# The end of a causal attention: order of its last scores, maximum's product and sums, and a mask selected head by head

## The chip, the cores and the metric

The kernel runs on the 8 NeuronCores of one Trainium2 chip, each with a batch element of its own and no traffic between them. The time is that of the slowest core, in microseconds on the device. Three runs of the kernel before gave 253.34, 254.01 and 254.05 us, median 254.01.

## The reference

Two transformer layers follow each other on x of 8 x 512 x 128. Cut to what matters here, the attention of the first layer:

```python
H, hd = 16, 8
Q, K, V = ...                                   # x @ W_qkv + b_qkv, split in heads
scores = jnp.einsum('bhqd,bhkd->bhqk', Q, K) / math.sqrt(hd)
scores = scores + slopes[:, None, None] * rel   # rel = key - query
scores = jnp.where(rel <= 0, scores, -jnp.inf)
attn = jax.nn.softmax(scores, axis=-1)
out = jnp.einsum('bhqk,bhkd->bqhd', attn, V).reshape(B, S, D)
return out @ W_out + b_out
```

Behind it come a mixture of 8 experts, a second attention (not causal) and a feed-forward network with fp4 quantization. x, normed and modulated, goes through each and is added to.

## The kernel before

One core computes one batch element: 512 queries (four blocks of 128) by 16 heads of 8. In the first attention ("a") the heads go by tiles s = 0 to 3 of four heads each (heads 12 to 15 are tile 3), and the sums by groups g = 0 to 3 of the same four heads. A program in Python writes out one list of tasks, `Attention.tasks` (line 77), and each engine walks through the same list and does its part of each task. So the place of a task in the list is its place in the queue of every engine at once. The engines meet through semaphores only.

The tasks that matter:

- **S s,n,i**: scores of a head, queries on the partitions (L469 on TensorE). VectorE adds the mask and takes the maximum of each row (L637).
- **MP s**: VectorE writes the maxima of the tile in two parts (L650, L652).
- **M s**: the maximum's product. TensorE transposes the negated maxima by a product with a negated identity (L473), and VectorE adds them to the queries `qs` (L656), so that the next scores come out with their maximum taken off.
- **T h,u**: transposed scores of head h, keys on the partitions (L487). u = 0 is key block 0 (512 queries), u = 1 block 1 (384 queries), u = 2 blocks 2 and 3 (256 and 128 queries, two matmuls). ScalarE takes the exponential into `a_pt` (L582). The banks that TensorE writes to are few: `transposed_bank` (lines 411 on) makes a T wait until ScalarE has emptied the bank, two tasks back, five from the second of tile 3 on.
- Behind T 4g+3,u GpSimd sets to zero what lies above the diagonal (affine_select, L692), for all four heads of the group with one instruction of 128x512 for each key block. The two blocks of u = 2 take two.
- **PV g,k**: the sum over key block k of exponentials by values, four heads side by side (L504). It waits for the count of selects in `masked`. Behind PV g,3 ScalarE copies the finished sums to `ot` (L593).
- **OT g**: `ot` is transposed back (L512), VectorE divides by the sum of the weights (L672, L674). For the last group it goes in two halves. P1 (L524) and P2 (L527) project and add to X.

In `tasks`, scores go first and what lies behind them (`behind`: T, PV and OT of the tile before) is mixed in between by a credit. At the end of the list the last maximum's product comes, and then `merge` (line 117) lays the rest of group 2 between the tasks of tile 3, two new to one old. GpSimd's part also has tasks between: before the end it multiplies the experts' third weight by a gate (L1419, 128x512 and 96x512). What follows the first attention begins with VectorE's addition to X (L680) behind P2, and the loads of the second half of the weights wait for that too.

Of the kernel before, what the change touches and what calls it, by code (L numbers as in the profile page):

```python
# [10 lines left out]
ALU = mybir.AluOpType  # L11
# [4 lines left out]
P = 128  # L16
S, D = 512, 128
TB = S // P
# [15 lines left out]
class Attention:  # L34
# [42 lines left out]
    def tasks(self, early, between):  # L77

        order, behind, credit = list(early), [], 0.0

        given, cost = 1.2, {"T": 1.0, "PV": 0.5 if self.causal else 0.8, "OT": 1.0}

        def follow():
            nonlocal credit
            credit += given
            while behind and credit >= cost[behind[0][0]]:
                credit -= cost[behind[0][0]]  # L90
                order.append(behind.pop(0))
            credit = min(credit, given)

        last = len(self.score_tiles) - 1
        for s in range(self.tiles):
            for n, tile in enumerate(self.score_tiles):
                order.append(("S", s, *tile))
                if n == 1 and s:
                    order.append(("M", s - 1))
                follow()  # L100
                if n == 2 and s:
                    behind = self.merge(behind, self.second(s - 1))
                if n == 2 and s and s + 1 < self.tiles:
                    order.append(("Q", s + 1))
                if s and s + 1 < self.tiles:
                    order += self.keys_made(s + 1, n - last // 2)
                order += between.get((s, n), [])
            order.append(("MP", s))
        order.append(("M", self.tiles - 1))
        return order + self.merge(behind, self.second(self.tiles - 1))  # L110

    def keys_made(self, s, step):

# [132 lines left out]
class Rstd:  # L246
# [15 lines left out]
    def gpsimd(self, pool, out, variance):  # L262
        self.given += 1
        pool.wait_ge(self.var_ready, self.given)
        self.nc.gpsimd.tensor_tensor(out, variance, self.power[:, 0:variance.shape[-1]], ALU.pow)\  # L265
            .then_inc(self.rstd_ready, 1)
# [86 lines left out]
class AttentionPhase:  # L353
# [41 lines left out]
    def tensor(self, pe, kind, *k):  # L395
        nc, att, sh, w, sem = self.nc, self.att, self.shared, self.w, self.sem
        ident = sh["ident"]
        qs, hT, pt, pv = sh["qs"], sh["hT"], sh["pt"], sh["pv"]
# [40 lines left out]
        if kind == "HT":  # L439
            for t in HALVES[k[0]]:  # L440
                last = nc.tensor.transpose(bank[:, t * P:(t + 1) * P], sh["hn"][:, t, :], ident[:, :])
        if kind in ("QB", "KB"):
            part = columns(k[0])
            last = nc.tensor.matmul(bank[:, part], w["wqk"][:, int(kind == "KB"), :], hT[:, part],
                                    start=True, stop=True)
        if kind in ("Q", "K"):
# [3 lines left out]
            for part in range(2):  # L450
                last = nc.tensor.matmul(bank, w["places"][rows, side, part, :], sh["parts"][rows, side, part, :],  # L451
                                        start=part == 0, stop=part == 1 and not consts)
            if consts:
                last = nc.tensor.matmul(bank, sh["consts"][:, side, 0:P], sh["consts"][:, side, P:P + S],
                                        start=False, stop=True)
        if kind == "V":
            for t in range(TB):
                last = nc.tensor.matmul(bank[:, t * D:(t + 1) * D], hT[:, t * P:(t + 1) * P], w["wv"][:, :],
                                        start=True, stop=True)
        if kind == "S":  # L460
            s, n, i = k
            self.slot("Q", s).wait_read(pe)
            h = s * att.per + i
# [11 lines left out]
        if kind == "T":  # L475
            h, u = k
            n = self.transposed(h, u)
            s = h // att.per
# [6 lines left out]
            for kb, c in att.units[u]:  # L485
                first = att.first_query(kb)
# [3 lines left out]
        if kind == "PV":  # L490
            g, kb = k
            if kb == 0:
                self.slot("V", 0).wait_read(pe)
                wait_all(pe, w["vaug_ready"])

                wait(pe, sem["ot_ready"], g)
            u, c = att.place[kb]
            if att.causal:
                pe.wait_ge(sem["masked"], TB * g + kb + 1)
            else:  # L500
                pe.wait_ge(sem["p_ready"], self.transposed(4 * g + 3, u) + 1)
            first = att.first_query(kb)
            for h in range(4):
                last = nc.tensor.matmul(pv[SPARE * h:SPARE * (h + 1), first:S], self.vaug[:, kb, 4 * g + h, :],  # L504
                                        pt[:, g % 2, h, c:c + S - first], start=kb == 0, stop=kb == TB - 1)
            if kb == TB - 1:
                last.then_inc(sem["pv_ready"], 1)
# [173 lines left out]
                                    bank.rearrange("p (t d) -> p t d", t=TB)[:, part], ALU.add).then_inc(slot.read, 1)  # L681


    def gpsimd(self, pool, kind, *k):
        if kind == "T" and self.att.causal and k[0] % 4 == 3:
            att, (h, u) = self.att, k
            g = h // 4
            pool.wait_ge(self.sem["p_ready"], self.transposed(h, u) + 1)
            for kb, c in att.units[u]:
                start = att.starts[u] + c  # L690
                p = self.shared["pt"][:, g % 2, :, start:start + P]
                self.nc.gpsimd.affine_select(p, p, [[0, 4], [1, P]], ALU.is_ge, 0.0, base=0, channel_multiplier=-1)\  # L692
                    .then_inc(self.sem["masked"], 1)
# [979 lines left out]
```

## Time and profile before

| | us |
|---|---|
| three runs, median | 254.01 (253.34 to 254.05) |
| the profiled execution | 252.82 |
| its span, slowest core (core 3) | 250.8 |
| spans of the eight cores | 248.6 to 250.8 |
| TensorE matmul busy | 222.3 (89%) |
| VectorE busy | 155.5 (62%) |
| ScalarE busy | 108.2 (43%) |
| GpSimd busy | 64.1 (26%) |

The span goes from the first to the last instruction of the core; the execution's own time has some 2 us around it. A busy share is an average over stages that wait for different things, so it doesn't tell what a stage hangs on. That is read from the chain of waits, which is followed back from the last instruction. PEclk, the granted clock of TensorE, is given as a part of full speed: 1.00 is 2.4 GHz, 0.50 is 1.2 GHz.

### The profile page before, as it was taken

Reading aid. Unit: us, or ns where it says so; the run is one execution under the profiler, and the core shown is the slowest. Engines: PE = TensorE matmul, PEld = TensorE weight load, DVE = VectorE, ACT = ScalarE, POOL = GpSimd, SP = SyncE. Lnnn points to the kernel's source line nnn. Section 1 sums busy time; section 2 is a strip of 40 time slices with the busy share of each in tenths; the row PEclk is TensorE's granted clock in tenths of the full one; section 3 lists DMA queues with packets and bytes.
Section 4 is the critical chain, followed back from the end, with each engine's and each line's share of the span. In section 5 each row is a group of like instructions: output and inputs, shape, how many; then the busy total and the mean of one; then the engine's idle time right before and its main releaser. Section 6 shows DMA issues by size and latency. Waiting matters only on the chain.

```text
span 250.8 us, 3595 instructions; the slowest of 8 cores (248.6 to 250.8 us)
## 1 busy us (share of the span) xinstructions
PE 222.3 (89%) x1178; PEld 140.4 (56%) x1178; DVE 155.5 (62%) x474; ACT 108.2 (43%) x205; POOL 64.1 (26%) x75
## 2 busy tenths in 40 slices
PE   7879398988959788899896999999989999889894
PEld 3537264655643353688685888845545457356363
DVE  1456944667850066395889747583698773526983
ACT  2547248576725431443330433206328750751340
POOL 7102702488962222431292001040000000101000
PEclk9995759999976999999999999999999997997999
DMA  5796050000000007200000000000000000000001
GB/s 125 176 314 168 13 220 1 0 3 0 3 0 3 0 20 200 77 0 3 1 0 0 3 0 0 3 0 1 0 0 4 0 3 0 0 0 3 0 0 42
DMA packets 7071, 8.69 MB, mean 35 GB/s; under 512 B 2399, under 2 KB 5407, under 8 KB 7054
## 3 DMA queue, kind: packets, MB, share of 16 engines
q1 hardware_dynamic: 6334, 7.68, 10.6%
q10 hardware_dynamic: 720, 0.79, 1.3%
q8 instruction: 10, 0.16, 0.3%
q14 instruction: 7, 0.06, 0.1%
HBM read 8.20 MB, written 0.26 MB: 34 GB/s over the span
## 4 chain that ended last, share of the span: by engine, by line
PE 62%; DVE 20%; ACT 10%; issue 4%; DMA 2%; POOL 1%; DVEq 0%; ACTq 0%
PE banks L750 10%; PE banks L487 7%; PE banks L504 7%; PE banks L767 7%; PE banks L469 6%; PE banks L222 6%; PE banks L451 4%; PE banks L520 3%; ACT a_pt L582 2%; PE banks L473 2%; ACT c_pt L582 2%; DMA X<-in_x 2%; PE banks L1564 2%; DVE maxparts L652 1%; DVE maxparts L650 1%
## 5 line engine op out<-in xcount | busy, mean ns | idle before, releaser
L222 PE MATMUL banks<-zeros_bf 128*128 128x512 bf16 x165 | 41.4, 396 | 1.4 <-POOL zeros_bf L1371 1.4
L469 PE MATMUL banks<-head_keys,qs 128*128 128x512 f32 (+2 forms) x96 | 37.5, 435 | 2.3 <-issue 1.2
L637 DVE CUSTOM_DVE_ANT_0 sums<-banks,mask 128x256 bf16<-128x256 f32 (+2 forms) x64 | 28.4, 487 | 16.3 <-PE banks L469 15.9
L487 PE MATMUL banks<-qs,head_keys 128*128 128x512 f32 (+2 forms) x96 | 33.1, 404 | 3.4 <-ACT a_pt L582 1.9
L582 ACT ACTIVATE a_pt<-banks 128x384 f32<-128x384 f32 (+1 forms) x48 | 23.8, 530 | 10.2 <-PE banks L487 9.8
L487 PEld LDWEIGHTS banks<-qs,head_keys 128*128 128x128 f32 x96 | 17.6, 208 | 18.1 <-ACT a_pt L582 8.4
L222 PEld LDWEIGHTS banks<-zeros_bf 128*128 128x128 bf16 x165 | 15.9, 101 | 20.5 <-issue 4.9
L469 PEld LDWEIGHTS banks<-head_keys,qs 128*128 128x128 f32 x96 | 18.5, 207 | 12.3 <-issue 10.2
L767 PE MATMUL banks<-w,moe_hid 128*128 128x128 f32 (+1 forms) x192 | 22.9, 276 | 2.9 <-DVE X L889 2.9
L767 PEld LDWEIGHTS banks<-w,moe_hid 128*128 128x128 f32 (+1 forms) x192 | 22.4, 191 | 4.4 <-issue 3.7
L640 DVE TENSOR_REDUCE c_negmax<-banks 128x1 f32<-128x512 f32 x32 | 20.9, 686 | 5.7 <-PE banks L469 5.6
L582 ACT ACTIVATE c_pt<-banks 128x512 f32<-128x512 f32 x32 | 17.7, 600 | 10.8 <-PE banks L487 10.4
L877 DVE TENSOR_TENSOR moe_hid<-moe_silu,banks 128x512 f32<-128x512 f32 (+1 forms) x24 | 15.8, 684 | 10.4 <-ACT moe_silu L808 7.6
L808 ACT ACTIVATE moe_silu<-banks 128x512 f32<-128x512 f32 (+1 forms) x24 | 14.1, 594 | 18.0 <-PE banks L750 15.6
L1368 POOL TENSOR_TENSOR w_low<-w_raw,w_high 128x704 fp32r<-128x704 f32 x8 | 13.4, 1683 | 32.4 <-ACT w_high L1514 32.4
L750 PE MATMUL banks<-moe_y_high,w_high 128*128 128x512 f32 (+1 forms) x48 | 19.6, 409 | 0.3 <-ACT moe_y_high L795 0.3
L750 PE MATMUL banks<-moe_y_low,w_high 128*128 128x512 f32 (+1 forms) x48 | 19.1, 397 | 0.6 <-DVE moe_y_low L842 0.6
L750 PE MATMUL banks<-moe_y_high,w_low 128*128 128x512 f32 (+1 forms) x48 | 18.9, 394 | 0.0
L692 POOL TENSOR_SCALAR_AFFINE_SELECT a_pt<-a_pt 128x512 f32<-128x512 f32 x16 | 10.0, 635 | 27.8 <-ACT a_pt L582 27.8
L265 POOL TENSOR_TENSOR f_rstd<-f_mv,power 128x2 f32<-128x2 f32 x2 | 1.5, 727 | 60.4 <-DVE f_mv L256 60.4
L672 DVE RECIPROCAL rec<-banks 128x16 f32<-128x16 f32 (+1 forms) x7 | 1.7, 241 | 20.4 <-PE banks L512 12.9
L504 PE MATMUL banks<-a_pt,a_vaug 128*32 128x512 f32 (+3 forms) x128 | 12.4, 474 | 1.0 <-POOL a_pt L692 1.0
(215 smaller groups left out, 343.6 us busy)
## 6 DMA issues: line engine op xcount, KB each, us to landing
w_raw<-in_W1T SPq DMA_DIRECT2D x2, 704.0 KB, 6.7
w_raw<-in_W2T SPq DMA_DIRECT2D x2, 704.0 KB, 9.8
w<-in_W3T SPq DMA_DIRECT2D x2, 512.0 KB, 11.7
wv_wide<-in_Wv SPq DMA_DIRECT2D x1, 512.0 KB, 4.8
bv_wide<-in_bv SPq DMA_DIRECT2D x1, 512.0 KB, 5.7
a_pt<-in_wmod ACTq DMA_DIRECT2D x1, 384.0 KB, 9.9
w<-in_W3T SPq DMA_DIRECT2D x1, 384.0 KB, 13.3
X<-in_x SPq DMA_DIRECT2D x1, 256.0 KB, 4.2
```

Of the source, the lines that this page charges most:

```text
L222: self.nc.tensor.matmul(bank[:, 0:n], self.zeros[:, 0:P], self.zeros[:, 0:n], start=True, stop=True)
L469: last = nc.tensor.matmul(bank[:, c:c + att.keys(q)], qs[:, s, q * P:(q + 1) * P], self.head_keys(h)[:, 0:att.keys(q)], start=True, stop=True)
L487: last = nc.tensor.matmul(bank[:, c:c + S - first], self.head_keys(h)[:, kb * P:(kb + 1) * P], qs[:, s, first:S], start=True, stop=True)
L504: last = nc.tensor.matmul(pv[SPARE * h:SPARE * (h + 1), first:S], self.vaug[:, kb, 4 * g + h, :], pt[:, g % 2, h, c:c + S - first], start= ...
L582: nc.scalar.activation(sh["pt"][:, g % 2, h % 4, start:start + width], self.transposed_bank(n)[0][:, 0:width], ACT.Exp)\
L637: last = nc.vector.tensor_tensor_reduce(sums, bank[:, c:c + keys], sh["mask"][:, S - keys:S], 1.0, LOWEST, ALU.add, ALU.max, top)
L640: last = nc.vector.tensor_reduce(top, bank[:, c:c + keys], AX.X, ALU.max)
L750: last = nc.tensor.matmul(out[0:CH[c], n % 3, :], weight[:, k, col:col + CH[c]], y[:, :], start=p == 0, stop=p == 2)
L767: last = nc.tensor.matmul(self.down_bank(e, t)[:, t * D:(t + 1) * D], self.hid[0:CH[c], e % 2, c, t * P:(t + 1) * P], w["w3"][0:CH[c], c, ...
L808: nc.scalar.activation(self.silu[0:CH[c], n % 3, :], self.up[0:CH[c], n % 3, :], ACT.Silu)\
L877: nc.vector.tensor_tensor(self.hid[0:CH[c], e % 2, c, :], self.silu[0:CH[c], n % 3, :], self.gate[0:CH[c], n % 3, :], ALU.mult).then_inc(s ...
L1368: nc.gpsimd.tensor_tensor(m["low"][:, :, cols], m["raw"][:, :, raw], m["high"][:, :, cols].bitcast(F32), ALU.subtract).then_inc(ready["low ...
```

## The change

The end of the causal attention's list is written out by hand in `causal_tail`. What was left of tile 2's transposed scores (T10,2 and T11,2) now stands ahead of M3; the sums of group 2, the transposition OT2 and the last scores come in a new order; and the last selection, that of key blocks 2 and 3 in heads 12 to 15, is made for each head by itself, both blocks with one instruction of 128x2x128, as soon as that head's exponential is there. `PV 3,2` and `PV 3,3` both wait for all four of them. Selects of other groups and units are as they were.

```diff
-        order.append(("M", self.tiles - 1))
-        return order + self.merge(behind, self.second(self.tiles - 1))
+        return order + (self.causal_tail(behind) if self.causal else
+                        [("M", self.tiles - 1)] + self.merge(behind, self.second(self.tiles - 1)))
+
+    def causal_tail(self, behind):
+        s, g, last = self.tiles - 1, self.groups - 1, len(self.units) - 1
+        turned = lambda u: [("T", s * self.per + i, u) for i in range(self.per)]
+        before = [task for task in behind if task[0] == "T"]
+        weigh = [task for task in behind if task[0] == "PV"]
...
+        first, middle, final = (turned(u) for u in range(last + 1))
+        return [*before, ("M", s), *first[:2], weigh[0], *first[2:], weigh[1], middle[0], weigh[2], *middle[1:3],
+                ("OT", g - 1), middle[3], *final[:2], ("PV", g, 0), *final[2:], *[("PV", g, k) for k in range(1, TB)],
+                *[("OT", g, *half) for half in self.halves(g)]]
...
-                pe.wait_ge(sem["masked"], TB * g + kb + 1)
+                by_head = self.by_head(4 * g, u)
+                pe.wait_ge(sem["masked"], TB * g + (TB // 2 + 4 if by_head else kb + 1))
...
+    def by_head(self, h, u):
+        return h >= self.att.heads - 4 and u == len(self.att.units) - 1
+
     def gpsimd(self, pool, kind, *k):
+        if kind == "T" and self.att.causal and self.by_head(*k):
+            h, u = k
+            start = self.att.starts[u]
+            p = self.shared["pt"][:, h // 4 % 2, h % 4, start:start + self.att.width(u)]\
+                .rearrange("p (k c) -> p k c", c=P)[:, 0:3:2, :]
+            pool.wait_ge(self.sem["p_ready"], self.transposed(h, u) + 1)
+            self.nc.gpsimd.affine_select(p, p, [[0, 2], [1, P]], ALU.is_ge, 0.0, base=0, channel_multiplier=-1)\
+                .then_inc(self.sem["masked"], 1)
         if kind == "T" and self.att.causal and k[0] % 4 == 3:
             att, (h, u) = self.att, k
             g = h // 4
+            if self.by_head(h, u):
+                return
```

In the list of tasks, from MP3 to the last sum, it reads so before and after:

```
before: MP3 M3 T10,2 T11,2 T12,0 T13,0 PV2,1 T14,0 T15,0 PV2,2 T12,1 T13,1 PV2,3 T14,1 T15,1 OT2
        PV3,0 T12,2 T13,2 T14,2 T15,2 PV3,1 PV3,2 PV3,3
after:  MP3 T10,2 T11,2 M3 T12,0 T13,0 PV2,1 T14,0 T15,0 PV2,2 T12,1 PV2,3 T13,1 T14,1 OT2 T15,1
        T12,2 T13,2 PV3,0 T14,2 T15,2 PV3,1 PV3,2 PV3,3
```

TensorE around M3, before, from T9,2 on (L473 is M3; the pairs of 128x256 and 128x128 at L487 are one T h,2 each):

```order
L487 MATMUL banks<-qs,head_keys 128x256
L487 MATMUL banks<-qs,head_keys 128x128
L473 MATMUL banks<-identr,maxparts 128x128 x4
L487 MATMUL banks<-qs,head_keys 128x256
L487 MATMUL banks<-qs,head_keys 128x128
L487 MATMUL banks<-qs,head_keys 128x256
L487 MATMUL banks<-qs,head_keys 128x128
L487 MATMUL banks<-qs,head_keys 128x512 x2
```

and with the change, where every line number is higher (L487 is L498, L473 is L484, L504 is L516, L512 is L524):

```order
L498 MATMUL banks<-qs,head_keys 128x256
L498 MATMUL banks<-qs,head_keys 128x128
L498 MATMUL banks<-qs,head_keys 128x256
L498 MATMUL banks<-qs,head_keys 128x128
L498 MATMUL banks<-qs,head_keys 128x256
L498 MATMUL banks<-qs,head_keys 128x128
L484 MATMUL banks<-identr,maxparts 128x128 x4
L498 MATMUL banks<-qs,head_keys 128x512 x2
```

Two transposed scores have gone from behind the product to ahead of it.

TensorE at the tail with the change, from the sum PV2,2 on (128x384 are T h,1; L516 with 128x128 is PV2,3, with 128x512 PV3,0):

```order
L516 MATMUL banks<-a_pt,a_vaug 32x256 x4
L498 MATMUL banks<-qs,head_keys 128x384
L516 MATMUL banks<-a_pt,a_vaug 32x128 x4
L498 MATMUL banks<-qs,head_keys 128x384 x2
L524 MATMUL banks<-ident,ot 128x128 x4
L498 MATMUL banks<-qs,head_keys 128x384
L498 MATMUL banks<-qs,head_keys 128x256
L498 MATMUL banks<-qs,head_keys 128x128
L498 MATMUL banks<-qs,head_keys 128x256
L498 MATMUL banks<-qs,head_keys 128x128
L516 MATMUL banks<-a_pt,a_vaug 32x512 x4
```

Before, PV2,3 stood behind two tasks of 128x384 and OT2 behind all four, and PV3,0 came ahead of all four T h,2; now one T is ahead of PV2,3, OT2 is one T earlier, and two T h,2 are ahead of PV3,0.

GpSimd's end of the first attention, before and with the change:

```order
L1419 TENSOR_TENSOR w<-w,mods 96x512 x2
L692 AFFINE_SELECT a_pt<-a_pt 128x4x128 x6
L1422 MEMSET wg_raw 128x384
```

```order
L1444 TENSOR_TENSOR w<-w,mods 96x512 x2
L717 AFFINE_SELECT a_pt<-a_pt 128x4x128 x4
L706 AFFINE_SELECT a_pt<-a_pt 128x2x128 x4
L1447 MEMSET wg_raw 128x384
```

Two of the six selects have become four of half the size. No DMA is moved.

## Rows read from the trace of the kernel before

**Rows 1.** The page's chain that ended last, by engine.

```profile
PE 62%; DVE 20%; ACT 10%; issue 4%; DMA 2%; POOL 1%; DVEq 0%; ACTq 0%
```

**Rows 2.** Span and mean granted clock of cores.

```profile
core 0: 250.0 us, clock 0.944
...
core 3: 250.8 us, clock 0.937
core 4: 250.1 us, clock 0.944
```

**Rows 3.** Chain of waits, core 3, 66 to 92 us: start, duration, what.

```profile
71.68 1.20 DVE maxparts L652
...
72.92 1.12 PE banks L473 x4
...
74.50 0.50 ACT a_pt L582
...
75.14 1.19 PE banks L487 x2
...
81.01 0.50 ACT ot L593
...
81.55 0.66 PE banks L512 x4
82.21 0.99 PE banks L504 x8
...
84.37 0.89 ACT a_pt L582 x2
...
85.32 0.65 POOL a_pt L692
...
86.01 1.06 PE banks L504 x16
...
89.70 1.14 PE banks L527 x8
```

**Rows 4.** Timeline of TensorE, core 3: start, duration, operation, count.

```profile
69.72 0.39 PE L487 MATMUL banks<-qs,head_keys 128*128 128x256 f32 x2
...
79.66 0.62 PE L487 MATMUL banks<-qs,head_keys 128*128 128x384 f32 x2
80.20 0.43 PE L504 MATMUL banks<-a_pt,a_vaug 128*32 128x128 f32 x8
...
83.13 1.13 PE L487 MATMUL banks<-qs,head_keys 128*128 128x256 f32 x8
```

**Rows 5.** Core 3 by 0.2 us: busy time of engines, then granted clock, DMA.

```profile
72.40:72.60 0.20, 0.00 (x0) 0.00 (x0) 0.20 (x1) 0.00 (x0) 0.20 (x1) 0.92 0.00 0
72.60:72.80 0.20, 0.00 (x0) 0.00 (x0) 0.20 (x1) 0.00 (x0) 0.20 (x1) 0.50 0.00 0
...
79.20:79.40 0.20, 0.20 (x8) 0.00 (x0) 0.00 (x0) 0.20 (x1) 0.00 (x0) 0.51 0.00 0
```

**Rows 6.** The same of core 0.

```profile
75.00:75.20 0.20, 0.20 (x2) 0.05 (x1) 0.00 (x0) 0.11 (x1) 0.20 (x1) 0.89 0.00 0
...
78.40:78.60 0.20, 0.20 (x8) 0.00 (x0) 0.00 (x0) 0.20 (x1) 0.00 (x0) 0.58 0.00 0
```

**Rows 7.** Chain of waits of core 0, 67 to 90 us.

```profile
73.02 0.66 PE banks L473 x4
...
74.58 0.87 PE banks L487 x2
...
88.84 1.14 PE banks L527 x8
```

**Rows 8.** Timeline of ScalarE, core 3.

```profile
69.69 0.95 ACT L582 ACTIVATE a_pt<-banks 128x384 f32<-128x384 f32 x2 [1.09 <-PE banks L487]
...
80.14 0.87 ACT L582 ACTIVATE a_pt<-banks 128x384 f32<-128x384 f32 x2 [0.52 <-PE banks L487]
```

**Rows 9.** Timeline of GpSimd, core 3.

```profile
70.35 2.47 POOL L1419 TENSOR_TENSOR w<-w,mods 96x512 f32<-96x512 f32 x2
```

**Rows 10.** GpSimd's groups by form: count, busy us, mean ns, idle before.

```profile
L692 POOL TENSOR_SCALAR_AFFINE_SELECT a_pt<-a_pt 128x512 f32<-128x512 f32 x16 | 10.0, 635 | 27.8 <-ACT a_pt L582 27.8
L1419 POOL TENSOR_TENSOR w<-w,mods 128x512 f32<-128x512 f32 x4 | 5.1, 1284 | 0.0
...
L1435 POOL TENSOR_TENSOR c_heads<-ident,mods 128x256 f32<-128x256 f32 x2 | 1.9, 927 | 0.0
...
L1362 POOL MEMSET a_vaug<- 128x64 f32 x1 | 0.2, 212 | 0.0
```

**Rows 11.** Timeline of VectorE, core 3.

```profile
74.08 0.69 DVE L656 TENSOR_TENSOR qs<-qs,banks 128x512 fp32r<-128x512 f32 x1 [1.21 <-PE banks L473]
```

More of the change, by code:

```diff
@@ L108, in tasks @@
             order.append(("MP", s))
-        order.append(("M", self.tiles - 1))
-        return order + self.merge(behind, self.second(self.tiles - 1))
+        return order + (self.causal_tail(behind) if self.causal else
[5 more added lines that the diff above has]
+        weigh = [task for task in behind if task[0] == "PV"]
+        assert len(before) + len(weigh) + 1 == len(behind) and len(weigh) == TB - 1
+        first, middle, final = (turned(u) for u in range(last + 1))
+        return [*before, ("M", s), *first[:2], weigh[0], *first[2:], weigh[1], middle[0], weigh[2], *middle[1:3],
+                ("OT", g - 1), middle[3], *final[:2], ("PV", g, 0), *final[2:], *[("PV", g, k) for k in range(1, TB)],
+                *[("OT", g, *half) for half in self.halves(g)]]
     def keys_made(self, s, step):
```

## The prediction

> **What bounds the kernel now.** I began with the shares of the chain that ended last: TensorE holds 62% of the span, so what the change moves on TensorE can matter [rows 1]. The list of cores comes next, since the time is that of the slowest: core 3 at 250.8 us, core 0 at 250.0 [rows 2]. Then the chain of waits of core 3 from 66 to 92 us, the end of the first attention. There every task of the change is on or beside the chain, and three waits end late [rows 3]:
>
> - Before the maximum's product M3 (L473). VectorE's L652 ends at 72.88, M3 starts at 72.92, and TensorE has had nothing since its last transposed score at about 70.1 [rows 3, 4].
> - The first transposed scores of the last heads (L487) start at 75.14, 2.22 us after M3. They wait until ScalarE has emptied the bank that T10,2 was written to (74.50 + 0.50 = 75.00) [rows 3].
> - ScalarE's last exponential ends at 84.37 + 0.89 = 85.26. Only then does GpSimd select (85.32), and the last two sums run from 86.01 to 87.07 [rows 3].
>
> Behind them lies the projection L527 at 89.70, and everything later begins with what it gives. No work of the second half is asked for earlier, so an us gained before 87.07 should arrive at the end whole.
>
> The clock is a fourth thing to see. On core 3 the granted clock is 0.50 from about 72.57 to 79.38, 6.8 us; on core 0 from 75.02 to 78.5, 3.5 us [rows 5, 6]. From M3's start to L527's, core 3 takes 89.70 - 72.92 = 16.78 us and core 0 takes 88.84 - 73.02 = 15.82 [rows 3, 7]. So the second 3.4 us at 1.2 GHz cost about 0.96 us.
>
> **Part 1: T10,2 and T11,2 ahead of M3.** Both are two matmuls, 0.39 us for one task at full clock [rows 4]. Their banks come free when ScalarE has done T8,2 and T9,2, in its row of two from 69.69 to 70.64 [rows 8]. So they end by about 70.64 + 0.14 + 0.39 = 71.2 (0.14 is what lies between 75.00 and 75.14), 1.7 us ahead of M3, and don't delay it. Their exponentials then end before 72.2. GpSimd can't select for group 2 until its multiplications end at 70.35 + 2.47 = 72.82 [rows 9], plus two selects of 0.635 [rows 10]: 74.1. The sum PV2,2 that needs them started at 78.85, so this stays hidden; PV2,1 needs none of them. If that cover went, PV2,2 would wait.
>
> What is late next is VectorE's addition to the queries, L656, 0.69 us [rows 11]. M3 to T12,0 becomes, at the low clock, 1.12 + 0.04 + 0.69 + 0.04 = 1.89 instead of 2.22: 0.33 sooner. At the full clock (core 0) it becomes 0.66 + 0.77 = 1.43 instead of 74.58 - 73.02 = 1.56: 0.13 sooner [rows 7]. The 0.33 on core 3 are gained in a stretch at 1.2 GHz that ends at a time of its own, so half is lost again: **0.17 us**. On core 0 the 0.13 leave more done before the clock falls and are worth up to double, 0.26.
>
> **Part 2: the sums between the scores.** Before, T12,1 and T13,1 start at 79.66, 0.28 apart, and PV2,3 follows at 80.20 [rows 4]. ScalarE copies ot from the finished sums behind T13,1's exponential: 81.01 to 81.51, and OT2 follows at 81.55 [rows 3]. Now PV2,3 stands right behind T12,1: it ends near 79.66 + 0.28 + 0.43 = 80.37, and ScalarE is free when T12,1's exponential is done, halfway through its row of two from 80.14 to 81.01, so at 80.57 [rows 4, 8]. The copy ends at 81.07, 0.44 sooner, and OT2 starts at 81.11. Behind it TensorE needs 0.59 (OT2, 0.66 without its tail) + 0.28 (T15,1) + 2 x 0.265 (T12,2, T13,2; four such take 1.06 of the row at 83.13) + 0.99 (PV3,0) = 2.39, then T14,2 with 0.40 to its end: 83.90. ScalarE in that time has T13,1, T14,1, T15,1, T12,2 and T13,2, five of 0.41 to 0.45, done by about 83.3: it is not yet the limit, though only 0.6 us from it. Two more exponentials, 0.02 + 0.82, end at 84.74. Before it was 85.26: **0.53 us** sooner. The selects for PV3,0 and PV3,1 lie an us and more ahead of them.
>
> **Part 3: the last selection by head.** Two selects of 128x512 behind the last head become four of 128x256, one behind each head; the last two sums both wait for the fourth. GpSimd's rows give 212 ns for a memset of 128x64, which is hardly more than its fixed part, 635 ns for the select of twice the new size, and 927 ns for a multiplication of 128x256 with broken-up patterns [rows 10]. I take 0.39 us: half of 0.635 and something for the fixed part, nearest to the row of the same operation. Before, 1.81 us pass from the last exponential's end to the end of the last sum (85.26 to 87.07). Now it is 0.05 to the select, 0.39, 0.04 to TensorE, 0.50 for PV3,2 (half of the 0.99 of a sum over 512 queries) and 0.43 for PV3,3 (as the row at 80.20), with no select between them: 1.41, **0.39 us** sooner [rows 3, 4]. With 0.21 it is 0.57. With 0.635 it is 0.14, less 0.22 because T14's select then holds up the last: about -0.1.
>
> **Sum.** 0.17 + 0.53 + 0.39 = 1.09 us on core 3; 0.26 + 0.53 + 0.39 = 1.18 on core 0. If core 3 remains the slowest, the profiled execution goes from 252.82 us (span 250.8) to 251.7. The median of the three runs is 254.01, 1.2 us above that execution, so I take the difference over to it: 254.0 - 1.1 = **252.9 us**. A measurement here tells about 0.3% (0.76 us) from no change.
>
> **The rivals.**
>
> *A, the clock stays up (252.2 us).* Core 3's clock fell at 72.57, before M3, behind 2.4 us of idle TensorE; core 0's fell at 75.02, after M3 [rows 5, 6]. With two score tasks in that gap (some 0.8 of 2.8 us) core 3 may keep the full clock at M3, and then it is no longer the slowest: core 0 is, at 250.0 - 1.2 = 248.8, hence 2.0 us less, and with core 4 beside it (250.1) about 1.8: 254.0 - 1.8. Against it: core 0 fell although it did M3 at full clock, and behind M3 the change leaves the 0.77 us of VectorE's addition with no work on TensorE, where two score tasks stood.
> The Trainium skill ("TensorE: Matmul & The Clock Gate", Part 1) has the low clock as the default that recent activity lifts; going by that alone the filled gap would keep it off, and the result would be A's.
>
> *B, half is absorbed (253.5 us).* The late steps of part 2 hang on ScalarE, 0.6 us from being the limit. If its tasks there cost a tenth more each, or a copy comes behind an exponential again, part 2 gives nothing; 0.17 + 0.39 = 0.56 remain, and with the select at 0.635 almost none (254.0).
>
> *C, slower: GpSimd's four selects.* They form a chain of their own from T12,2's exponential, which ends at about 82.9, less 0.17 for part 1: the last sum ends at 82.78 + 4c + 0.97. With the old end at 87.07 the gain is gone at c = 0.83 us for one select, and it is slower by more than 0.3% from c = 1.02. At the 927 ns of the broken-up multiplication it gives +0.4 us (254.4), at the 1284 ns of one of 128x512 +1.8 (255.8). For it speaks that the new pattern skips a block between its two; against it, that the old one, four blocks apart from each other, costs 635 ns for twice as much.
>
> *D, nothing (253.9 us).* The gap behind M3 is emptier than before, and the slowest core gets one stretch of 3.4 us more at 1.2 GHz: +0.96 against -1.09. Also here belongs that the gain on the first attention doesn't reach the end, for which I see no cause.
>
> **How the numbers follow.** Forecast 0.50, A 0.20, B 0.17, C 0.04, D 0.09. Faster by over 0.3%: 0.45 of the forecast's 0.50, A's 0.20, 0.06 of B: 0.71. Within 0.3%: 0.05 + 0.10 + C's lower half 0.02 + 0.06 of D, and a little for the spread of the runs, 0.22. Slower: 0.07. The range goes from below A with the smallest select and core 0's gain (254.0 - 1.8 - 0.5, 251.7) to D and a spread of 0.4 above it (254.3).
>
> **What would show it.** Right: M3 to the first of L498 is 1.4 to 1.9 us and VectorE's addition ends last there; TensorE has two score tasks between its last scores of keys and M3; OT2 starts within 0.05 us of the ot copy, earlier than before counted from M3; each new select takes 0.35 to 0.45 us; from M3's start to the end of the last sum 13.1 us on a core with two low stretches, about 12.0 on one with a single one. From there to the end nothing differs. Wrong: selects over 0.6 us or back to back at the end; ScalarE without a pause from ot's copy to the last exponential; a low clock of 6.8 us on most cores; a longer stretch from L527 to the end.

## The result and the profile after

The change makes the kernel slower. The median is 255.42 us over 13 runs, against 253.08 us for the kernel before over 13; the ratio is 1.0091 with a 95% interval of 1.0065 to 1.0117. I had forecast 252.9, with 254.3 as the upper end. One execution in each 13 ran slow, with the cores of one die at a lower clock (272.37 and 271.23 us), and every ratio and interval here leaves such executions out. Each ratio is to the kernel before, measured beside it.

The cores of the profiled execution (256.3 us), which answer to [rows 2]:

```profile
core 0: 249.8 us, clock 0.943
core 1: 251.2 us, clock 0.932
core 2: 251.8 us, clock 0.925
core 3: 244.9 us, clock 0.970
core 4: 251.0 us, clock 0.930
core 5: 254.3 us, clock 0.913
core 6: 250.3 us, clock 0.932
core 7: 247.4 us, clock 0.944
```

In these two profiles the spread has grown, 244.9 to 254.3 where it was 248.6 to 250.8, but that of before was narrower than usual. In the mean of 70 executions of the kernel before and 12 of the change the slowest core took 251.0 us before and takes 253.4 now, the mean of the eight cores 248.8 and 250.5, and their spread 5.7 and 6.5. So some two thirds of the loss are in all cores, and the mean granted clock went with it, from 0.948 to 0.934. In the profile above the slowest core is also the one with the lowest mean clock.

The chain of waits of the slowest core, core 5, which answers to [rows 3]. L662 and L664 are the old L650 and L652, L484 is M3, L516 the sums, L539 the old L527:

```profile
69.66 0.96 DVE maxparts L662
70.64 1.78 DVE maxparts L664
72.46 0.68 PE banks L484 x4
73.16 0.70 DVE qs L668
73.90 1.22 PE banks L498 x2
...
80.65 0.66 PE banks L524 x4
81.31 0.58 PE banks L498 x5
81.89 0.99 PE banks L516 x8
82.89 0.39 PE banks L498 x2
83.30 0.50 ACT a_pt L594
83.86 0.80 POOL a_pt L706 x2
84.70 0.90 PE banks L516 x16
...
88.23 1.14 PE banks L539 x8
```

What was meant to come is there. M3 to the first of the next scores is 73.90 - 72.46 = 1.44 us, and VectorE's addition ends last. At the end the chain goes through the exponential of T14,2, which ends at 83.80, and two selects of GpSimd in a row, 0.80 us. The last exponential, T15,2's, isn't on it. ScalarE's timeline has the two together, ending at 84.17:

```profile
83.30 0.87 ACT L594 ACTIVATE a_pt<-banks 128x384 f32<-128x384 f32 x2 [0.53 <-PE banks L498]
```

From there to the end of the last sums at 85.60 are 1.43 us, where it was 1.81 [rows 3]; on core 0 it is 83.95 to 85.38, 1.43 as well. Each select takes 406 ns:

```profile
L717 POOL TENSOR_SCALAR_AFFINE_SELECT a_pt<-a_pt 128x512 f32<-128x512 f32 x14 | 8.8, 636 | 24.9 <-ACT a_pt L594 24.9
L706 POOL TENSOR_SCALAR_AFFINE_SELECT a_pt<-a_pt 128x256 f32<-128x256 f32 x4 | 1.6, 406 | 0.4 <-ACT a_pt L594 0.4
```

Two things are there that I hadn't forecast. The first is the second row of the chain: VectorE's write of the maxima takes 1.78 us, where L652 took 1.20 [rows 3]. GpSimd's timeline of core 5 beside it:

```profile
69.28 2.50 POOL L1444 TENSOR_TENSOR w<-w,mods 96x512 f32<-96x512 f32 x2
71.73 1.22 POOL L717 TENSOR_SCALAR_AFFINE_SELECT a_pt<-a_pt 128x512 f32<-128x512 f32 x2
```

The first of the two selects ends near 72.34, and VectorE's instruction at 72.42. Before, the multiplications ended at 72.82 [rows 9] and L652 at 72.88 [rows 3]. In both kernels the small VectorE instruction ends some 0.06 us behind the GpSimd instruction that stands beside it.

The second thing lies far behind the change. From L527's start to the end core 3 needed 250.8 - 89.70 = 161.1 us before [rows 2, 3]; core 5 now needs 254.3 - 88.23 = 166.1. In the chain of core 5, first and last of the experts' groups that differ:

```profile
100.34 5.52 PE banks L775 x16
...
134.66 4.54 PE banks L792 x24
```

and in that of core 1 of the kernel before:

```profile
100.44 3.96 PE banks L750 x16
...
133.20 2.92 PE banks L767 x24
```

The same matmuls take 1.56 and 1.62 us longer. By stretches, core 5 after: busy time of PE, PEld, DVE, ACT and POOL, then the granted clock, third from last:

```profile
98.00:100.00 2.00, 1.36 (x6) 0.41 (x4) 0.40 (x1) 1.27 (x2) 0.00 (x0) 1.00 0.97 280
100.00:102.00 2.00, 1.66 (x5) 1.31 (x6) 0.29 (x1) 0.00 (x0) 1.55 (x2) 0.67 0.24 61
102.00:104.00 2.00, 2.00 (x6) 1.60 (x5) 0.69 (x1) 0.60 (x1) 1.01 (x1) 0.50 0.00 0
132.00:134.00 2.00, 0.44 (x2) 0.00 (x0) 1.97 (x5) 0.59 (x1) 1.55 (x3) 1.00 0.00 0
134.00:136.00 2.00, 1.34 (x7) 1.37 (x8) 1.97 (x5) 0.00 (x0) 0.00 (x0) 0.71 0.00 0
136.00:138.00 2.00, 2.00 (x11) 2.00 (x11) 1.85 (x5) 0.01 (x1) 0.00 (x0) 0.50 0.00 0
```

TensorE had been idle for parts of the two or three us ahead of each fall (1.36 of 2.00 us busy, 0.44 of 2.00), and did most of its next group at 1.2 GHz. Those waits exist in the kernel before too. On its core 1 the clock did not fall at them:

```profile
98.00:100.00 2.00, 1.45 (x6) 0.51 (x5) 0.30 (x1) 1.27 (x2) 0.00 (x0) 1.00 0.91 258
100.00:102.00 2.00, 1.56 (x7) 1.28 (x8) 0.39 (x1) 0.32 (x1) 1.46 (x2) 1.00 0.23 54
132.00:134.00 2.00, 0.80 (x7) 0.83 (x8) 1.97 (x7) 0.00 (x0) 0.09 (x1) 1.00 0.00 0
134.00:136.00 2.00, 2.00 (x20) 2.00 (x20) 1.90 (x6) 0.00 (x0) 0.00 (x0) 1.00 0.00 0
```

Over the eight cores of the two profiles the time from L527's start to the end goes from 160.9 to 163.2 us in the mean. The time from L650's start to L527's stays at 18.3 and 18.2: it is 0.5 us shorter at the same clock, but six cores now have 6.8 us of low clock in it, and two had.

### The profile page after: what moved, and what is told of

It reads as the page before. It is cut to its first block, busy times and chain, and to the rows that moved or that the text cites. A ratio compares the mean times of both kernels' runs of the same rounds, so it can differ in the third digit from the quotient of the medians.

```text
span 254.3 us, 3597 instructions; the slowest of 8 cores (244.9 to 254.3 us)
## 1 busy us (share of the span) xinstructions
PE 228.0 (90%) x1178; PEld 144.8 (57%) x1178; DVE 156.2 (61%) x474; ACT 108.8 (43%) x205; POOL 64.3 (25%) x77
## 4 chain that ended last, share of the span: by engine, by line
PE 68%; DVE 18%; ACT 8%; issue 3%; POOL 1%; DVEq 0%; ACTq 0%; POOLq 0%
PE banks L775 10%; PE banks L233 8%; PE banks L498 8%; PE banks L480 7%; PE banks L792 7%; PE banks L516 7%; PE banks L462 5%; PE banks L532 3%; PE banks L484 2%; DVE maxparts L664 1%; PE banks L1035 1%; ACT a_pt L594 1%; PE banks L465 1%; PE banks L1038 1%; PE banks L1589 1%
## 5 line engine op out<-in xcount | busy, mean ns | idle before, releaser
L480 PE MATMUL banks<-head_keys,qs 128*128 128x512 f32 (+2 forms) x96 | 39.0, 452 | 2.3 <-issue 1.2
L498 PE MATMUL banks<-qs,head_keys 128*128 128x512 f32 (+2 forms) x96 | 34.6, 418 | 3.3 <-ACT a_pt L594 1.7
L498 PEld LDWEIGHTS banks<-qs,head_keys 128*128 128x128 f32 x96 | 18.0, 210 | 18.5 <-ACT a_pt L594 9.0
L792 PE MATMUL banks<-w,moe_hid 128*128 128x128 f32 (+1 forms) x192 | 24.5, 288 | 2.9 <-DVE X L914 2.9
L480 PEld LDWEIGHTS banks<-head_keys,qs 128*128 128x128 f32 x96 | 19.6, 219 | 12.6 <-issue 10.1
L792 PEld LDWEIGHTS banks<-w,moe_hid 128*128 128x128 f32 (+1 forms) x192 | 24.1, 203 | 4.4 <-issue 3.8
L652 DVE TENSOR_REDUCE c_negmax<-banks 128x1 f32<-128x512 f32 x32 | 21.2, 686 | 7.1 <-PE banks L480 6.9
L775 PE MATMUL banks<-moe_y_high,w_high 128*128 128x512 f32 (+1 forms) x48 | 20.3, 423 | 0.3 <-ACT moe_y_high L820 0.3
L775 PE MATMUL banks<-moe_y_high,w_low 128*128 128x512 f32 (+1 forms) x48 | 19.6, 408 | 0.0
L717 POOL TENSOR_SCALAR_AFFINE_SELECT a_pt<-a_pt 128x512 f32<-128x512 f32 x14 | 8.8, 636 | 24.9 <-ACT a_pt L594 24.9
L516 PE MATMUL banks<-a_pt,a_vaug 128*32 128x512 f32 (+3 forms) x128 | 12.6, 488 | 0.4 <-POOL a_pt L706 0.4
```

Of the source, the lines that this page charges most:

```text
L480: last = nc.tensor.matmul(bank[:, c:c + att.keys(q)], qs[:, s, q * P:(q + 1) * P], self.head_keys(h)[:, 0:att.keys(q)], start=True, stop=True)
L498: last = nc.tensor.matmul(bank[:, c:c + S - first], self.head_keys(h)[:, kb * P:(kb + 1) * P], qs[:, s, first:S], start=True, stop=True)
L652: last = nc.vector.tensor_reduce(top, bank[:, c:c + keys], AX.X, ALU.max)
L775: last = nc.tensor.matmul(out[0:CH[c], n % 3, :], weight[:, k, col:col + CH[c]], y[:, :], start=p == 0, stop=p == 2)
L792: last = nc.tensor.matmul(self.down_bank(e, t)[:, t * D:(t + 1) * D], self.hid[0:CH[c], e % 2, c, t * P:(t + 1) * P], w["w3"][0:CH[c], c, ...
```

## The experiments

Two theories stood after the result. **Theory 1**: the tail itself is shorter, and the loss comes from the clock of TensorE, which falls at other waits once the rest of the program starts elsewhere. **Theory 2**: GpSimd's select, started early, holds up VectorE's maxima. The rivals were that the selects by head cost it, and that some work became longer in itself.

In what follows "tail" is the time from L650's start to L527's, and "rest" that from L527's start to the end of the core, both read from the chain of waits and the list of cores, for cores with a single low stretch of 3.4 us in the tail unless said otherwise. Before, the tail is 17.99 to 18.13 us on the six such cores.

**The order alone** (`order_only`): the last selection as before.

```diff
     def by_head(self, h, u):
-        return h >= self.att.heads - 4 and u == len(self.att.units) - 1
+        return False
```

> The changed order of the tail, with the last selection as before (two selects of 128x512 behind T15,2). Theory 1 (the tail itself is shorter, and the loss comes from TensorE's clock, which falls in other places once the rest of the program stands otherwise against the chip's time): the time from VectorE's L650 to L527 gains some 0.4 us less than the change does at the same clock, and low stretches appear near 131 and 186 us on several cores; the time is above before by 0.3 to 1%. Rival (the selects by head are the loss): this kernel is no slower than before, 252.5 to 253.2 us.

Ratio 1.0167 (1.0130 to 1.0203), 257.32 us: slower than the change, beyond the range that I gave, with the selects by head gone. They are not the loss. Its tail is 17.88 to 17.99 on five cores (four of which have a second fall of 3.4 us just behind it), against 17.50 and 17.55 of the change: 0.4 us, as expected. What made this kernel slower than the change stays open: the profiled execution, 254.85 us, was its fastest, with rests of 161.0 to 163.3, while six more took 257.0 to 257.6. The low stretches that I expected on several cores are there on two each.

**The selects alone** (`select_only`), the old order:

```diff
-        return order + (self.causal_tail(behind) if self.causal else
-                        [("M", self.tiles - 1)] + self.merge(behind, self.second(self.tiles - 1)))
+        order.append(("M", self.tiles - 1))
+        return order + self.merge(behind, self.second(self.tiles - 1))
```

> The old order, with the last selection head by head. Theory 1: the last sums end some 0.4 us sooner (1.4 us instead of 1.81 behind the last exponential); whether the whole is faster hangs on where the clock falls, between 252.3 and 254.5 us. Rival (selects by head are the loss): slower than before by 1 to 2 us.

Ratio 1.0000 (0.9969 to 1.0031). The tail is 17.60 to 17.71 us, 0.40 less than before in the mean. That gain doesn't show in the whole.

**The two scores put back behind M3** (`scores_behind`), all else as in the change:

```diff
-        return [*before, ("M", s), *first[:2], ...
+        return [("M", s), *before, *first[:2], ...
```

> The change, but T10,2 and T11,2 stay behind M3. Theory 2 (GpSimd's select of group 2, now started while VectorE writes the maxima, holds VectorE's second instruction up by 0.58 us): that instruction takes 1.20 us again and not 1.78, and M3 starts 0.5 to 0.6 us sooner counted from L650. Rival (it is longer since TensorE or ScalarE work beside it): it stays at 1.20 as well, so the next call has to part them. Whole time: if the moved scores alone bring the later falls of the clock, 252.0 to 253.0; if any shift of the tail does, 253.5 to 255.5.

Ratio 1.0040 (1.0005 to 1.0074), 254.07 us, inside the second of my two cases, in which any shift of the tail brings the falls. L664 is back at 1.20 us, and the tail is 17.06 to 17.16: 1.0 us less than before.

**The two scores ahead of M3, nothing else** (`scores_ahead_only`):

```diff
+        early = [task for task in behind if task[0] == "T"] if self.causal else []
+        behind = [task for task in behind if task not in early]
-        order.append(("M", self.tiles - 1))
+        order += [*early, ("M", self.tiles - 1)]
         return order + self.merge(behind, self.second(self.tiles - 1))
```

> The old kernel with nothing but T10,2 and T11,2 ahead of M3. Theory 2: VectorE's second instruction of the maxima takes 1.78 us, so M3 starts 0.58 us later and the start of T12,0 is later than before by 0.2 to 0.4 us. Whole time 253.0 to 255.5; my forecast's part 1 would have 252.9.

Ratio 1.0073 (1.0049 to 1.0097). L652 takes 1.78 us on all eight cores. The tail is 18.46 and 18.47 on the two cores with 3.4 us low, and 19.5 on the six with 6.8 us. So this part of the change makes the tail longer by 0.4 us, and with its now empty wait behind M3 more cores have the longer low stretch there: six, where it was two before.

**The select held back** (`select_late`), to part theory 2 from its rivals:

```diff
+            if (h, u) == (att.heads - 5, len(att.units) - 1):
+                pool.wait_ge(self.sem["max_ready"], att.tiles)
```

> The change, with GpSimd's select of group 2's last blocks made to wait until VectorE has written the maxima. Theory 2 (the select beside it holds VectorE's second instruction up): that instruction takes 1.20 us again, M3 starts 0.58 us sooner and L650 to L527 takes 17.0 to 17.1 us on a core with one low stretch of 3.4 us. Rival (the two scores or exponentials beside it do): 1.78 us as in the change. Whole time anywhere from 252.5 to 255.5, by where the clock falls.

The scores and exponentials stay ahead of M3; only the select is later. Core 1, VectorE:

```profile
70.19 0.96 DVE L662 CAST maxparts<-a_negmax 128x16 fp32r<-128x16 f32 x1
71.19 1.19 DVE L664 TENSOR_TENSOR maxparts<-a_negmax,maxparts 128x16 fp32r<-128x16 f32 x1
```

and GpSimd:

```profile
69.85 2.48 POOL L1446 TENSOR_TENSOR w<-w,mods 96x512 f32<-96x512 f32 x2
72.45 1.22 POOL L719 TENSOR_SCALAR_AFFINE_SELECT a_pt<-a_pt 128x512 f32<-128x512 f32 x2
```

1.19 again, on all eight cores: theory 2 holds. The tail is 16.93 to 17.00 us, 1.1 less than before. And yet the kernel takes 253.53 us, ratio 1.0025 (1.0001 to 1.0048). Now the whole riddle is in the rest: 161.7 to 164.5 us, where before had 160.4 to 161.7.

**A delay in the kernel before** (`before_delay05`), the plainest test of theory 1: one VectorE addition whose result nobody reads, behind L527. The attention is not touched. It measured 0.69 us, some 0.6 on the path. TensorE's wait there is filled with 34 matmuls on zeros in the kernel before and in the change, to keep it busy; the delay comes with two more of them (36).

```diff
+            nc.vector.tensor_tensor(sh["sums"][:, 0, :], sh["mask"][:, :], sh["mask"][:, :], ALU.add)
             moe.vector(dve, fp4_weights, later)
...
-        keep(pe, idle, 34 * BANK)
+        keep(pe, idle, 36 * BANK)
```

> The kernel before, unchanged in its attention, with one more VectorE addition of 128x512 (about 0.6 us, result unused) on the path behind L527 and two more filling matmuls beside it. Theory 1 (the work behind L527 runs slower where it starts elsewhere against the clock's falls): in the profiles of before most cores need 160.4 to 161.2 us from L527 to the end; cores of other kernels that start 0.5 to 0.6 us otherwise need 162.9 to 163.3. So the delay costs well more than itself: 253.8 to 256 us. Rival (a delay costs what it lasts): 253.2 to 253.4.

Ratio 1.0123 (1.0077 to 1.0168), 255.41 us. A delay of 0.6 us costs 2.2 us by the medians and 1.9 at the least by the interval. The rest is 160.8 to 165.8 us, on cores of one execution that run the same program: core 6 has 3.7 us of low clock in it, core 5 17.1.

**A delay in the change** (`after_delay`), an addition of 128x1024, 1.23 us, at the same place, with 39 of those matmuls in place of 34:

> The change, with one more VectorE addition of 128x1024 (about 1.1 us, result unused) on the path between L527 and the experts' norm, and 5 more filling matmuls beside it. Theory 1 (the program behind L527 is slower only since TensorE's clock falls at other waits in it): the low stretches some 45 us behind L527 move off or become fewer, and the added 1.1 us is not paid: 254.0 to 255.5, no slower than the change's own 255.3. Rival (something in the work itself was lengthened by the change): 256.3 to 256.6, the change plus 1.1 us.

254.93 us, ratio 1.0085 (1.0057 to 1.0113): 1.2 us of added work on the path, and no slower than the change without it (1.0091). But the low stretch some 45 us behind L527 has not become rarer, as I had expected: five of the eight cores have it (at 46.6 to 46.9), as in the change's own profile. What became less is the low clock behind L527 as a whole, 9.0 us in the mean of the cores where the change has 13.2.

**Delays with the select held back** (`late_delay05`, `late_delay11`), the same two additions:

> The change with GpSimd's select held back until the maxima are written, and the delay of 0.6 us behind L527. Theory 1: the low stretch 45 us behind L527 goes on most cores, so the time is no longer than without the delay (253.5), 252.2 to 253.5. Rival: 254.1.

> The same with a delay of 1.2 us. Theory 1: as with the shorter one, 252.3 to 253.8, and the work behind the delay takes 160.4 to 161.2 us on cores with a single low stretch in the tail. Rival: 254.7.

The shorter gave 255.94 us, 1.0108 (1.0056 to 1.0159): my expectation missed, and so did the rival's 254.1. Only three of its cores lost the stretch at 45 us; two needed 165.2 and 165.3. The longer gave 253.54, 1.0018 (0.9982 to 1.0054), as expected: no core has a low stretch near 45 us, and the eight rests, less 1.2, are 160.8 to 161.6. Between these two a longer delay gave the shorter time.

**Filling the waits** (`after_fill`, `before_fill`): matmuls on zeros ahead of M3 (8, or 11 in the kernel before), and 8 in the wait near 131 us.

```diff
-                if k[0] == att.tiles - 1 and not att.causal:
+                if k[0] == att.tiles - 1:
                     slot.wait_free(pe)
-                    sh["clock"].keep(pe, bank, att.keep["M"])
+                    sh["clock"].keep(pe, bank, 8 * BANK if att.causal else att.keep["M"])
...
+            if e == 3:
+                keep(pe, self.misc, 8 * BANK)
```

> The change, with filling matmuls on zeros in two waits of TensorE: 8 of 512 columns ahead of M3 and 8 ahead of the fourth expert's down projection (the wait of 2.2 us near 131 us). Theory 1: no low stretch at M3 nor near 131 us; L650 to L527 takes 16.5 to 16.9 us; the whole 251.0 to 253.0. Rival (the loss is not the clock): 254.5 to 256.

> The kernel before with the same two fillings (11 matmuls ahead of M3, as its wait is longer). Theory 1: faster than before by 0.3 to 1.5 us, and the change with fillings is then faster than this one by 0.3 to 0.8 us, its own gain in the tail. Rival: within 0.3% of before, and the change with fillings 2 us slower than this.

Both missed: 256.05 us, 1.0130 (1.0078 to 1.0182), and 256.10, 1.0113 (1.0080 to 1.0147). At their own places the fillings did what they should. On core 1 of the change with fillings the tail is 16.07 us and the group near 131 takes 2.94. But the clock fell later instead, on that core at 172.8 and 186.5 for 6.8 us each, and its rest is 166.0; two more of the eight cores have the same two falls. So to mend two waits isn't to mend the clock. It moves the falls on.

**GpSimd's multiplications moved** (`w3_moved`): the last two of the experts' third weight go from ahead of the maxima to behind the select of T15,0, where GpSimd waited for 1.8 to 3.0 us in the change.

```diff
-        (3, 0): [("WO", 0)], (3, 11): [("W3", 2, 1)]}
+        (3, 0): [("WO", 0)]}
...
-    for n in range(5):
+    for n in range(4):
         between.setdefault((3, 2 + 2 * n), []).append(("W3", n // 2, n % 2))
...
+    at = a_tasks.index(("T", L0.heads - 1, 0)) + 1
+    a_tasks[at:at] = [("W3", 2, 0), ("W3", 2, 1)]
```

> The change, with GpSimd's last two multiplications of the experts' third weight moved from ahead of the maxima to behind the select of T15,0. Theory 2 in its wide form (any GpSimd instruction with two inputs or a select holds VectorE's small instructions up until it ends): VectorE's two instructions of the maxima take 0.7 to 1.0 and 0.2 to 0.8 us and no longer 1.0 and 1.78, M3 starts 1 us or more sooner, and L650 to L527 takes 16 to 16.6 us with one low stretch. Narrow form (only the select does): 1.0 and 1.2 or more. Whole time 251.5 to 255.5, by the clock.

252.16 us, ratio 0.9940 (0.9904 to 0.9975): faster than both. Core 1, timeline:

```profile
70.99 0.18 DVE L662 CAST maxparts<-a_negmax 128x16 fp32r<-128x16 f32 x1
71.20 0.19 DVE L664 TENSOR_TENSOR maxparts<-a_negmax,maxparts 128x16 fp32r<-128x16 f32 x1
...
71.45 0.66 PE L484 MATMUL banks<-identr,maxparts 128*128 128x128 f32 x4
72.03 0.64 POOL L717 TENSOR_SCALAR_AFFINE_SELECT a_pt<-a_pt 128x512 f32<-128x512 f32 x1 [1.36 <-ACT a_pt L594]
72.15 0.69 DVE L668 TENSOR_TENSOR qs<-qs,banks 128x512 fp32r<-128x512 f32 x1 [0.76 <-PE banks L484]
```

The two instructions take 0.18 and 0.19 us, on all eight cores. The wide form of theory 2 holds, by far more than I expected: of the 2.17 us that the two took in the kernel before (0.97 and 1.20) 1.8 were a wait for GpSimd's end, and 2.4 of the 2.74 in the change. The last two rows bound it: VectorE's addition to the queries, which reads one of its inputs from a bank, takes the same 0.69 us with a select beside it.

**The same move in the old order** (`before_w3_moved`), and **the delay in the moved one** (`w3_moved_delay05`):

> The old order, with GpSimd's last two multiplications behind the select of T15,0. Theory 2: the two VectorE instructions of the maxima take 0.2 us each as with the change, M3 starts 1.8 us sooner counted from L650, and L650 to L527 takes 16.2 to 16.6 us on a core with one low stretch or none. As a whole 250.5 to 253.5, by where the clock falls; if the change's order adds nothing to it, as fast as the change with the multiplications moved (252.2); if the order is worth what the tail shows (0.6 us), slower by 0 to 1 us.

> The change with the multiplications moved, and the VectorE addition of 0.6 us behind L527. Theory 1: what lies behind the delay again takes 160.4 to 161.2 us on cores that have no low stretch near 45 us behind L527, and those have become more; 251.3 to 252.6, no slower than without the delay. Rival (a delay costs itself): 252.8.

The first gave 251.15 us, 0.9904 (0.9866 to 0.9941), the second 250.83, 0.9892 (0.9837 to 0.9946), from other rounds with a kernel before of 253.06. Core 2 of the old order, which has no low stretch in its tail:

```profile
70.58 0.19 DVE maxparts L650
...
85.41 1.14 PE banks L527 x8
```

That is a tail of 14.83 us. With the change's order (`w3_moved`) the tail without a low stretch is 13.76 or 13.77 on six cores, with one 15.20 against 16.21. So the order and the selects by head are worth 1.0 to 1.1 us in the tail at one and the same clock. Yet the old order with this move is the one measured faster (0.9904 against 0.9940, intervals that just overlap): in `w3_moved` all eight cores have a low stretch 45 us behind L527, in `before_w3_moved` three have one near 46 to 47. In the mean of their executions the eight cores are level, 246.0 and 246.3 us; it is the slowest core that differs, 249.6 and 248.9. With 0.6 us of useless work behind L527 none of the eight has it in `w3_moved_delay05`, and that is below the 251.3 that I gave as the lower end. It is the lowest median of the study, though on six runs, and its interval overlaps that of the old order with the move.

**The rest by where the clock falls.** The program behind L527 is the same in all kernels without a delay or filling there. The table takes together 30 of the 48 cores of six profiles (before, the change, `order_only`, `select_only`, `scores_behind`, `scores_ahead_only`), worked out from L527's start, the span, and the start of each low stretch. The other 18 cores have other sets of falls and need 160.8 to 163.3. A last low stretch that begins within 1.5 us of the end is left out:

| low stretches behind L527 (us behind its start, length where not 3.4) | rest, us | kernels it was seen in |
|---|---|---|
| 136.2 | 160.4 to 160.5 | before; scores ahead only |
| 119.4, 136.5 | 161.0 to 161.3 | before, order only, selects only |
| 44.7, 136.9 | 161.7 to 161.8 | the change, selects only, scores behind |
| 45.2, 99.9, 137.5 | 162.3 to 162.4 | the change, scores behind |
| 98.0 (6.8), 121.9, 139.0 | 162.9 to 163.0 | the change |
| 44.9, 99.5 (6.8), 123.4, 140.5 | 164.5 to 164.7 | the change, scores behind |
| 12.5, 46.6, 101.2 (6.8), 125.1, 142.2 | 166.1 | the change |

Cores of different kernels with the same falls agree within 0.4 us. So what lies behind L527 wasn't altered. It takes 160.4 to 166.1 us by where the clock falls. In its profile the kernel before stands at the low end with all eight cores, 160.4 to 161.7; it isn't always there, as other executions of it have cores of up to 253.1 us.

## Why the prediction was wrong, point by point

- **Part 1, the two scores ahead of M3: wrong.** They do end ahead of M3, and M3 to T12,0 is 1.44 for the 1.43 that I gave for full clock. But they do delay M3, in a way that I hadn't priced. I called GpSimd's select hidden since nobody waited for it early, and asked only what it waits for. It ran right behind the multiplications, beside VectorE's write of the maxima, and held it up by 0.58 us. The part that I put at -0.17 us, or -0.26 on a core with one low stretch, costs 0.4 on such a core (`scores_ahead_only`, 18.46 against 18.07).
- **Part 2 and 3: right.** Part 2: `scores_behind` against `select_only` is -0.57 us in the mean, for -0.53. Part 3: `select_only` is -0.40, for -0.39; one select takes 406 ns for my 390, and behind the last exponential it is 1.43 us for my 1.41. From M3's start to the end of the last sum the change takes 85.60 - 72.46 = 13.14 us on core 5, with two low stretches, and 85.38 - 73.37 = 12.01 on core 0, with one, for my 13.1 and 12.0. All parts together, with the select held back: -1.1 us, for -1.18 on a core with one low stretch. At equal clock without a fall: -1.05.
- **"An us gained before 87.07 should arrive at the end whole", and "from there to the end nothing differs": the step that failed most.** The work is the same and nobody asks for it earlier; that much was right. But its length hangs on where the low stretches lie in it, and the slowest core of the change needs 166.1 us for what took at most 161.7. Two of the signs of being wrong that I had named were seen, 6.8 us of low clock on most cores and a longer stretch from L527 to the end.
- **Rival A** had the clock stay up at M3 on a late core. Seen: six of eight cores with 6.8 us low there, where two had it.
- **Rival D** named the right kind of thing, more of the low clock, but at one place and at 0.96 us, as a plain loss of the gain. It stood at 0.09, and the sign it gave was "no change". It also named a gain that doesn't reach the end, and found no cause for it; the cause is the clock in the rest. The Trainium skill's rule that I weighed ("TensorE: Matmul & The Clock Gate", Part 1) was applied to one wait only, and was to be asked at every wait behind the change. The falls shown above agree with it in that each stands behind waits; the same waits on core 1 of the kernel before brought none.
- **Rival B**, ScalarE as the limit of part 2: no. It still pauses for 0.53 us ahead of its last two exponentials, and part 2 gave its gain.
- **Rival C**, GpSimd's four selects as the bound: no. 0.406 us each is far under 0.83.

One reading of the rows was off: core 0's clock fell at 75.16 and not at 75.02, as 0.89 in a slice of 0.20 us says [rows 6]. Nothing hangs on it.

The 0.58 us was there to be read in the trace before. L652 ended at 72.88 and the multiplications at 72.82 [rows 3, 9]. For the tile before, on the same core, the copy L650 ended at 60.58, just behind a multiplication that ended at 60.54, and L652 took 0.19 us, while GpSimd stood still until 60.80:

```profile
59.84 0.74 DVE L650 CAST maxparts<-a_negmax 128x16 fp32r<-128x16 f32 x1
60.62 0.19 DVE L652 TENSOR_TENSOR maxparts<-a_negmax,maxparts 128x16 fp32r<-128x16 f32 x1
59.26 1.28 POOL L1397 TENSOR_TENSOR mods<-mods,c_heads 128x512 f32<-128x512 f32 x1
60.80 1.22 POOL L692 TENSOR_SCALAR_AFFINE_SELECT a_pt<-a_pt 128x512 f32<-128x512 f32 x2 [0.25 <-ACT a_pt L582]
```

The Trainium skill ("GPSIMD Engine Reference", Key points) says that GpSimd shares its SBUF interfaces with VectorE, with contention for VectorE instructions in a 2-port mode or with two SBUF inputs. The runs agree for two of the instructions: L664, with two such inputs, went from 0.19 to 1.20 and 1.78 us; L668, with one of its inputs in PSUM, stayed at 0.69. The copy L662 has one input and was held up as well, 0.97 us for 0.18; whether it runs in a 2-port mode no run here shows.

**What stays open.** What sets where the first falls lie in a given execution isn't settled: the cores of one profile differ in it from the start of the program. The Trainium skill ("TensorE: Matmul & The Clock Gate", Part 1) says that the activity monitor runs freely and doesn't start anew with the kernel, and the differing first falls (15.8 to 18.0 us in seven cores of before, 25.2 in core 5) fit that. I can't foretell from the list of instructions which falls a shift will bring; the table only says what each set costs. Nor does it say why the two fillings ended worse than none, or why the change's order alone was the slowest of all.

## What to carry to other kernels

- Ask of each GpSimd instruction that moves what VectorE does beside it, not only who waits for its result. A 0.2 us copy behind the last reduction took 1 us here, and the cure was to put 2.5 us of GpSimd work into a wait of its own.
- Before a small gain is forecast, read the waits of TensorE behind it. Where the clock can fall at several of them, a shift counts for more than its length: one of 0.6 us cost 1.2% in one kernel here and nothing in another. Compare tails and rests of each core at equal clock, or a good edit is thrown away, or a bad one kept, for its luck.
- With the slowest of eight cores as the measure, look at the mean of the cores beside it. For the change both were longer (by 2.4 and 1.7 us); between the last two orders only the slowest core differed.

## What the runs showed of the hardware that I had not expected

- VectorE's 128x16 copy and two-input subtraction, 0.18 and 0.19 us alone, end about 0.06 us behind the end of the GpSimd instruction beside them, up to 1.78 us in all. On core 3 of `after_delay` the copy took 3.41 us: it started at 64.52, and ended 0.04 us behind two selects that ended at 67.89.
- Useless VectorE work of 0.6 us made one kernel 1.2% slower (`before_delay05`), and another no slower: 250.83 against 252.16 us (`w3_moved_delay05` and `w3_moved`, each beside its own runs of before at 253.06 and 253.22; the intervals of the two ratios overlap).
- Keeping TensorE busy in two waits took their falls of the clock away and, on three of the change's eight cores, brought two of 6.8 us forty and more us later.
